# Local attention: value projections with tokens on the partitions, for two heads at once

**Trace summary.** The page is one execution under the profiler, slowest core; times in us unless marked ns, Lnnn a source line. Parts: engine busy times, 40 slices in busy tenths (PEclk is TensorE's granted clock), DMA queues, the critical chain, the costliest instruction groups (busy, mean ns, idle before and its releaser), DMA issues. The chain is left out here.

```text
span 1514.5 us, 22991 instructions
## 1 busy us (share of the span) xinstructions
PE 1326.2 (88%) x7960; PEld 1025.0 (68%) x7996; DVE 923.5 (61%) x1817; ACT 691.4 (46%) x1580; POOL 678.9 (45%) x586
## 2 busy tenths in 40 slices
PE   5799848999999999975979659889999999999898
PEld 5699733444444443455879637668889889999777
DVE  6365667766666666544956857545655545555465
ACT  3354424544445445422435224356555545555553
POOL 5556445966756756436545264453111111111153
PEclk9999958999999999985989969899999999999999
DMA  7355030000000000025244130121000000000101
GB/s 278 113 180 184 29 87 1 1 1 1 1 1 1 1 1 1 1 103 180 81 146 146 47 122 1 35 70 36 1 2 1 2 1 1 1 1 2 67 15 42
DMA packets 51272, 75.09 MB, mean 50 GB/s; under 512 B 4032, under 2 KB 42080, under 8 KB 51168
## 3 DMA queue, kind: packets, MB, share of 16 engines
q1 hardware_dynamic: 48096, 65.30, 13.1%
q0 software_dynamic: 3072, 8.39, 1.7%
HBM read 57.17 MB, written 16.52 MB: 49 GB/s over the span
## 5 line engine op out<-in xcount | busy, mean ns | idle before, releaser
L855 POOL TENSOR_TENSOR gqa_PS<-gqa_PT 128x512 f32<-128x512 f32 x128 | 160.5, 1276 | 150.2 <-ACT gqa_PT L916 92.2
L1344 POOL TENSOR_TENSOR win_E<-win_E,win_inverse 128x512 f32<-128x512 f32 x64 | 66.6, 1040 | 296.5 <-DVE win_inverse L1467 296.5
L959 DVE TENSOR_REDUCE gqa_M<-gqa_A_ps 128x2 f32<-128x1024 f32 x126 | 153.1, 1215 | 68.8 <-PE gqa_A_ps L1107 68.4
L916 ACT ACTIVATE gqa_PT<-gqa_ring 128x512 f32<-128x512 f32 x256 | 139.1, 601 | 89.6 <-PE gqa_ring L1115 83.0
L1382 ACT ACTIVATE win_E<-win_S_ps,win_negmax 128x128 f32<-128x128 f32 x256 | 90.4, 365 | 117.4 <-DVE win_negmax L1463 117.3
L1126 PE MATMUL gqa_V_ps<-gqa_PT,gqa_V 128*64 128x512 f32 x512 | 128.5, 623 | 6.2 <-DVE gqa_sumT L969 4.8
L285 POOL TENSOR_TENSOR moe_wi_l<-moe_wi_raw,moe_wi_h 128x2048 fp32r<-128x2048 f32 x16 | 74.3, 4643 | 124.8 <-ACT moe_wi_h L319 124.7
L460 DVE CAST moe_h_h<-moe_hg 128x320 fp32r<-128x320 f32 x128 | 67.0, 524 | 79.6 <-ACT moe_hg L336 79.4
L1761 POOL TENSOR_TENSOR ffn_f_l<-ffn_f,ffn_f_h 128x512 fp32r<-128x512 f32 x48 | 62.4, 1301 | 83.1 <-ACT ffn_f_h L1784 83.1
L562 PE MATMUL moe_bank<-moe_h_h,moe_wo_h 128*128 128x320 f32 x256 | 83.4, 326 | 6.9 <-DVE moe_h_l L461 6.9
L336 ACT ACTIVATE moe_hg<-moe_bank 128x320 f32<-128x320 f32 x128 | 56.0, 437 | 72.3 <-PE moe_bank L551 71.5
(11 more groups left out here) (283 smaller groups left out, 3915.0 us busy)
## 6 DMA issues: line engine op xcount, KB each, us to landing
moe_wi_raw<-in_L_ffn_wi SPq DMA_DIRECT2D x16, 1024.0 KB, 5.4
moe_wo_raw<-in_L_ffn_wo SPq DMA_DIRECT2D x16, 1024.0 KB, 8.1
moe_xg<-slots SPq DMA_DIRECT2D x16, 256.0 KB, 7.7
expert_rows<-moe_ys SPq DMA_DIRECT2D x16, 256.0 KB, 2.2
slots<-moe_h_l SPq DMA_DIRECT2D x5, 512.0 KB, 8.8
all_X<-in_L_attn_x SPq DMA_DIRECT2D x4, 512.0 KB, 5.6
win_raw<-in_L_attn_Wo SPq DMA_DIRECT2D x8, 256.0 KB, 2.9
win_raw<-in_L_attn_Wq SPq DMA_DIRECT2D x6, 256.0 KB, 2.9
```

The costliest lines, as they stand in the source:

```text
L855: nc.gpsimd.tensor_tensor(PS[:, i, f, :], PT[:, f, 2 * i, :], PT[:, f, 2 * i + 1, :], ALU.add).then_inc(s["add"], 1)
L916: nc.scalar.activation(PT[:, f, k, :], ring[:, bank_of("S", g, k, f), :], ACT.Exp, scale=SCALE).then_inc(s["ex"], 1)
L959: nc.vector.tensor_reduce(M[:, j, p, :], first_scores(g, j)[:, :, 0:L], AX.X, ALU.max).then_inc(s["mx"], 1)
L1344: nc.gpsimd.tensor_tensor(E[:, t % 2, :, :], E[:, t % 2, :, :], inverse[:, t % 2, :].unsqueeze(2).to_broadcast([P, BLK * PAIRS, KEYS]), AL ...
```

**Timings so far.**

| what | value |
|---|---|
| time, median of 3 runs | 1519.19 us (1518.78 to 1522.29) |
| the profiled execution: its time | 1516.27 us |
| the profiled execution: its span | 1514.5 us |
| mean granted TensorE clock | 0.941 of full speed |
| TensorE matmul busy in the whole span | 1326.2 us (88%) |
| VectorE, ScalarE, GpSimd busy | 923.5, 691.4, 678.9 us |

**Reference program.**

```python
H, HK, HD, WIN = (16, 4, 128, 64)
q = (x @ Wq).reshape(B, nb, WIN, HK, nrep, HD)
k = (x @ Wk).reshape(B, nb, WIN, HK, HD)
v = (x @ Wv).reshape(B, nb, WIN, HK, HD)
kcat = concatenate([k_prev, k], axis=2)
vcat = concatenate([v_prev, v], axis=2)
scores = einsum('bnqhrd,bnkhd->bnhrqk', q, kcat) * scale
scores = where(allowed, scores, NEG)
attn = softmax(scores, axis=-1)
out = einsum('bnhrqk,bnkhd->bnqhrd', attn, vcat)
return out.reshape(B, T, H * HD) @ Wo
```

**Modification.** Values of a pair of heads (0 and 1, 2 and 3) come from two jobs, `v0` and `v1`. Each has two token tiles; the tokens are the stationary operand and the value weights of both heads, 256 columns, the moving one. The result has tokens on the partitions, so the value transposes and `vT` are gone. It fills the odd blocks of `V`; the even ones (the second half of one tile and the first half of the next) are made by GpSimd with multiplications by one. Inside a tile the two windows stand in another order, so keys are laid out anew and the mask's first block is swapped. Heads have 7 and 5 jobs by turns in place of 8, the order of the weight pieces changes, and a plan table deals out the jobs.

```diff
-    per_head = ["v", "q0", "w0", "q1", "w1", "q2", "k", "q3"]
-    jobs = [("x", k) for k in range(KD)] + [(n, h) for h in range(NKV) for n in per_head]
+    per_head = [["k", "q0", "v0", "q1", "v1", "q2", "q3"], ["q0", "q1", "k", "q2", "q3"]]
+    jobs = [("x", k) for k in range(KD)] + [(n, h) for h in range(NKV) for n in per_head[h % 2]]
+    V_BUF = [0, 1, 0, 2]
+    BEGUN = first_of[1] + 1
+    PLAN = [[[], [(1, "q1")], [], [(1, "k")], [], [(1, "q2")], [(1, "q3")], [(2, "k")]],
+            [[], [(2, "q0")], [(2, "v0")], [(2, "q1")], [(2, "v1")], [(2, "q2")], [(2, "q3")], [(3, "q0")]],
+            [[], [(3, "q1")], [], [(3, "k")], [], [(3, "q2")], [(3, "q3")], [(4, "x"), (5, "x")]],
+            [[(4, "k")], [(4, "q0")], [(4, "v0")], [(4, "q1")], [(4, "v1")], [(4, "q2")], [(4, "q3")], [(5, "q0")]]]
...
-        if h + 1 < NKV:
-            cut = [0, 1, 2, 3, 4, 5, 6, 8, 8]
-            todo = [(0, KD + HEAD * (h + 1) + i) for i in range(HEAD)]
-        else:
-            cut = [1, 2, 2, 3, 5, 7, 8, 10, 10]
-            todo = [(1, i) for i in range(KD + HEAD)]
...
-        pieces = [(h, n) for h in range(NKV) for n in ("kv", "q", "o")]
+        pieces = [(h + a, n) for h in range(0, NKV, 2) for a, n in ((0, "kv"), (0, "q"), (1, "kv"), (1, "q"), (0, "o"), (1, "o"))]
...
+        def window_keys(c, h, n):
+            first, step = h % 2 * (2 * HALF_K - 1) + n // 2, HALF_K - 1 + n % 2
+            return kT[c][:, first:first + step + 1:step, :]
...
+            def values_of_even_blocks(b, h, half, c):
+
+                pool.wait_ge(s["jl"] if c else s["jh"], NJ * b + jobs.index((f"v{half}", h)) + 1)
+                step = V_BUF[h + 1] - V_BUF[h]
+                bufs = slice(V_BUF[h], V_BUF[h + 1] + 1, step)
+                n = BLK * 2 * half
+                last = n + 2 * BLK if half == 0 else n + BLK
+                done = 4 * NKV * b + 4 * h + 4 * half + 2 * c
+                for i, (part, to, of) in enumerate(((slice(0, WIN), slice(n, n + 2 * BLK, BLK), slice(n + 1, n + 2 * BLK, BLK)),
+                                                    (slice(WIN, P), slice(n + BLK, last + 1, BLK), slice(n + 1, last, BLK)))):
+                    nc.gpsimd.tensor_tensor(V[c][part, bufs, to, :], f32(V[c][part, bufs, of, :]),
+                                            ones[part, 0:1].unsqueeze(2).unsqueeze(3).to_broadcast([WIN, 2, len(range(n + 1, of.stop, BLK)), HD]), ALU.mult
+                                            ).then_inc(s["vd"], 1)
+                    pool.wait_ge(s["vd"], done + i + 1)
...
-            for i in range(2, EARLY):
-                weight_lo(i)
+            weight_lo(3)
+            pool.wait_ge(s["wlo"], 4)
+            for half in range(2):
+                for c in range(2):
+                    values_of_even_blocks(0, 0, half, c)
+            weight_lo(4)
+
+            def copies(b, h, t):
+
+                if h % 2 == 0 or t < 2 or is_last(b) and h == NKV - 1:
+                    return []
+                return [(b + (h + 1) // NKV, ((h + 1) % NKV, t - 2, c)) for c in range(2)]
...
             load_table(nc, glob, ACT.Exp)
             weight_hi(0)
-            after = {1: [1], 3: [2], 5: [3], 9: [4]}
-            for i in range(KD + HEAD):
+            weight_hi(1)
+            after = {1: [2], 4: [3], 7: [4]}
+            for i in range(BEGUN):
                 job_hi(0, i)
...
-                elif name[0] == "w":
-                    if is_first(b) and h == 0:
-                        pe.wait_ge(s["const"], 6)
-                    for j in range(NT):
-                        n = int(name[1:]) * NT + j
-                        ins = nc.tensor.transpose(bank[:, j * P:(j + 1) * P], vT[:, n * WIN:n * WIN + KEYS], ident[:, :])
+                elif name[0] == "v":
+                    if is_first(b):
+                        pe.wait_ge(s["wlo"], pieces.index((h + 1, "kv")) + 1)
+                    for j in range(2):
+                        tile = 2 * int(name[1:]) + j
+                        ins = split3(bank[:, j * 2 * HD:(j + 1) * 2 * HD], lambda a, k: xt[a][:, k, tile * P:(tile + 1) * P],
+                                     lambda c, k: w["kv"][c][:, h:h + 2, 1, k, :], KD)
...
-            def values(h, t, g):
+            def values(b, h, t, g):
+                if h % 2 == 0:
+                    pe.wait_ge(s["vd"], 4 * NKV * b + 4 * h + (4 if t < 2 else 8))
```

More of the change, by code:

```diff
@@ L1178, in window_attention_phase @@
     NEG = -1e30
-    per_head = ["v", "q0", "w0", "q1", "w1", "q2", "k", "q3"]
-    jobs = [("x", k) for k in range(KD)] + [(n, h) for h in range(NKV) for n in per_head]
+    per_head = [["k", "q0", "v0", "q1", "v1", "q2", "q3"], ["q0", "q1", "k", "q2", "q3"]]
+    jobs = [("x", k) for k in range(KD)] + [(n, h) for h in range(NKV) for n in per_head[h % 2]]
     NJ = len(jobs)
-    los = [sum(name != "v" for name, _ in jobs[:i]) for i in range(NJ + 1)]
-    NLO = los[-1]
-    HEAD = len(per_head)
-    def job_slots(h, t):
-        if h + 1 < NKV:
-            cut = [0, 1, 2, 3, 4, 5, 6, 8, 8]
-            todo = [(0, KD + HEAD * (h + 1) + i) for i in range(HEAD)]
-        else:
-            cut = [1, 2, 2, 3, 5, 7, 8, 10, 10]
-            todo = [(1, i) for i in range(KD + HEAD)]
-        first = [(1, 0)] if (h, t) == (NKV - 2, NT - 1) else []
-        return [todo[cut[2 * t]:cut[2 * t + 1]], todo[cut[2 * t + 1]:cut[2 * t + 2]] + first]
+    NLO = NJ
+    first_of = [jobs.index((per_head[h % 2][0], h)) for h in range(NKV)] + [NJ]
+    V_BUF = [0, 1, 0, 2]
+    BEGUN = first_of[1] + 1
+    PLAN = [[[], [(1, "q1")], [], [(1, "k")], [], [(1, "q2")], [(1, "q3")], [(2, "k")]],
[3 rows of a table added]
+    def job_slots(h, t):
+        return [[(n // NKV, jobs.index((name, n % NKV))) for n, name in PLAN[h][2 * t + part]] for part in range(2)]
     def back(h, t, n):
@@ L1215, in window_attention_phase @@
         xt = [mem.sb(f"xt_{c}", [P, KD, L], F32R) for c in "hl"]
-        kT = [mem.sb(f"kT_{c}", [P, 2, WIN + L], F32R) for c in "hl"]
-        vT = mem.sb("vT", [P, WIN + L], F32)
-        V = [mem.sb(f"V_{c}", [P, 2, NT * BLK, HD], F32R) for c in "hl"]
+        HALF_K = NT + 1
+        kT = [mem.sb(f"kT_{c}", [P, 4 * HALF_K - 1, WIN], F32R) for c in "hl"]
+        V = [mem.sb(f"V_{c}", [P, 3, NT * BLK, HD], F32R) for c in "hl"]
         qT = [mem.sb(f"qT_{c}", [P, 2, NT * BLK, R, WIN], F32R) for c in "hl"]
@@ L1225, in window_attention_phase @@
         inverse = mem.sb("inverse", [P, 2, BLK * PAIRS], F32)
+        ones = mem.sb("ones", [P, 1], F32)
         E = mem.sb("E", [P, 2, BLK * PAIRS, KEYS], F32)
@@ L1234, in window_attention_phase @@
         Y_ps = mem.ps("Y_ps", [P, NT, D])
-        s = {n: mem.sem(n) for n in ("whi wlo const mvs rsd xn j jh jl sc mx ex rec pn tp ph pl pv ch cl y res "
+        s = {n: mem.sem(n) for n in ("whi wlo const mvs rsd xn j jh jl sc mx ex rec pn vd tp ph pl pv ch cl y res "
                                      "met dve pool").split()}
         w_in = [mem.sem(f"w_in{i}") for i in range(2)]
-        pieces = [(h, n) for h in range(NKV) for n in ("kv", "q", "o")]
+        pieces = [(h + a, n) for h in range(0, NKV, 2) for a, n in ((0, "kv"), (0, "q"), (1, "kv"), (1, "q"), (0, "o"), (1, "o"))]
         EARLY = 5
@@ L1265, in sequences, with own_keys, own_values @@
             body(n_batch - 1)
+        def own_keys(c, h):
+            n = h % 2 * (2 * HALF_K - 1)
+            return kT[c][:, n:n + 2 * HALF_K, :].rearrange("p (q t) c -> p q t c", q=2)[:, :, 0:NT, :]
+        def window_keys(c, h, n):
+            first, step = h % 2 * (2 * HALF_K - 1) + n // 2, HALF_K - 1 + n % 2
+            return kT[c][:, first:first + step + 1:step, :]
+        def own_values(c, h, half):
+            step = V_BUF[h + 1] - V_BUF[h]
+            return V[c][:, V_BUF[h]:V_BUF[h + 1] + 1:step, BLK * 2 * half + 1:BLK * 2 * (half + 1):BLK, :]
         def is_first(b):
@@ L1312, in _ @@
             own.link(nc.gpsimd.memset(mhalf[:, :], -0.5))
+            own.link(nc.gpsimd.memset(ones[:, :], 1.0))
             for c in range(2):
                 for i in range(2):
-                    nc.gpsimd.memset(f32(kT[c][:, i, 0:WIN]), 0.0).then_inc(s["const"], 1)
-            nc.gpsimd.memset(vT[:, 0:WIN], 0.0).then_inc(s["const"], 1)
+                    nc.gpsimd.memset(f32(kT[c][:, i * (2 * HALF_K - 1) + NT, :]), 0.0).then_inc(s["const"], 1)
+            pool.wait_ge(s["const"], 4)
+            for c in range(2):
+                own.link(nc.gpsimd.memset(f32(V[c][WIN:P, :, 0, :]), 0.0))
             nc.gpsimd.tensor_copy(ident_b[:, :], ident[:, :]).then_inc(s["const"], 1)
-            for i in range(2):
+            for i in range(3):
                 weight_lo(i)
+            def values_of_even_blocks(b, h, half, c):
+                pool.wait_ge(s["jl"] if c else s["jh"], NJ * b + jobs.index((f"v{half}", h)) + 1)
+                step = V_BUF[h + 1] - V_BUF[h]
+                bufs = slice(V_BUF[h], V_BUF[h + 1] + 1, step)
[8 more added lines that the diff above has]
```

(67 more changed lines are left out.)

**Forecast.** TensorE's full queue was taken to bound the stage: about 11 us saved over 8 pairs, plus 1 for empty portions, less 1 at the start, gave 11 us less, 1508 us, range 1503 to 1514.5.

**Effect.** The kernel now needs 0.89% less time.

The changed kernel takes 1506.88 us (median of 4 runs, 1504.85 to 1510.15), the kernel before 1520.74 us beside it (1518.78 to 1522.62): a ratio of 0.9911, 95% interval 0.9886 to 0.9936, so 10 to 17 us less (13.9 us between the medians). The profiled execution took 1505.79 us with a span of 1504.1 us, where before it was 1516.27 and 1514.5 us.

The account below looks back on a forecast made before the run.

Parts of the forecast that it names:

- That TensorE bounds the stage: Changed stage: TensorE busy all 60 us of a mid-stage window, VectorE and ScalarE about 33 us, GpSimd 9.5 us.
- The price of the transposes: TensorE's queue: four value transposes hold it for 0.36 us, so dropping 16 saves 1.44 us a pair of heads.
- The price of the narrower value matmuls: TensorE's queue: 24 matmuls of 256 columns in place of 12 of 512 cost 0.06 us a pair.
- Portions that were empty: Behind the transposes: values waited for their low part by some 0.1 us a head; 1 to 2 us more gained.
- That fewer copies of ScalarE and VectorE bring nothing: Changed stage: eight jobs fewer to copy in each sequence on VectorE and ScalarE save no time.
- GpSimd's copies fit into a step: Eight copies a pair, 1.04 us each, at most 4.3 us behind one scaling, within a step of 5.6 to 7 us.
- The strongest way to a slower kernel: GpSimd's copies take twice 1.04 us, scalings come late, over 30 us given back: about 1540 us; chance of slower 0.05.
- The start: First steps: about 8 us of copies delay the first scaling to near 1005 us; TensorE idles some 4 us, 0 to 3 lost.

**Why the prediction was right, and where its terms were off.**

The main cause of the measured outcome: the value transposes left TensorE's queue, which is full in this stage. A sequence (16 steps) in the middle went from 106.0 to 101.6 us, 4.4 us less. Putting the 16 transposes of each pair of heads back into the queue of the changed kernel and nothing else made such a sequence 3.5 us longer, and twice as many made it 7.0 us longer. Over the stage's steps 4 to 60 of 64 (14 of 16 heads) the change saved 16.2 us.

- **That TensorE bounds the stage** was right. It is busy for 101.5 of 101.6 us of a middle sequence in the changed kernel.
- **The price of the transposes**, 0.36 us for four and 1.44 us a pair of heads, was too low by a fifth. Four cost 0.44 us when put back once or twice, 1.75 us a pair. The prediction took the distance from the first transpose to the next matmul for the whole price. The matmuls behind come 0.09 us late as well (four of 256 columns take 0.56 us there and 0.47 us otherwise), and eight transposes in a row hold the queue for 0.79 us: each costs 0.11 us. The price of the narrower value matmuls, 0.06 us a pair, was right: 1.43 us a job for 1.40 us, and a pair has two.
- **Portions that were empty** (steps without a projection behind the transposes), counted at 0.1 us a head: right in size, 0.11 us around such a portion when it was put back. What was not counted is where jobs stand. With the job or jobs of every head's last step in front of its transposes, among them two `x` jobs, TensorE waited 2.0 us for the second `x` job's bank in each of three sequences and the kernel took 11 us more. What the transposes leave of the gain, 4.4 - 3.5 = 0.9 us a sequence, is a remainder: plan, fewer copies and all else together, not taken apart.
- **That fewer copies of ScalarE and VectorE bring nothing** was not quite right. In the old kernel with 12 of 16 transposes left out and all copies kept, TensorE had two new waits for VectorE's low parts in sixteen steps, 0.9 us together, and the sequence gained 1.5 us, where 24 transposes at 0.11 us make 2.6 us. So taking the transposes out of the old kernel alone does not give their full price: the rest needs the new plan or the fewer copies. How it divides between these two was not measured.
- **GpSimd's copies fit into a step**: right. Two take 2.15 us at full size, 1.72 us where one is smaller; the four of a step 4.3 us, and TensorE does not wait for them in the middle (idle for 0.1 us a sequence). The strongest way to a slower kernel, copies at twice the price, did not come.
- **The start** is the term that was mis-sized. The forecast wait came: the first scaling at 1003.00 us with the whole stage 2.3 us earlier, and 4.36 us of idle time for "some 4 us". But of these "0 to 3 us lost" were counted, since the first steps hold fewer jobs and waited before too, and the first four steps became 4.6 us longer (28.4 for 23.8 us). TensorE's idle time there rose by 5.6 us (2.05 to 7.68 us), and its busy time fell by only 1.0 us (21.75 to 20.72 us) despite the fewer jobs. Part of that is the clock: the kernel with twice the transposes put back has the same 118 matmuls recorded in these steps, at full clock, and they took 18.33 us, 2.4 us less than at the changed kernel's 0.88. In that run the first scaling came 5.1 us behind the first scores instead of 7.9, and the wait for it was 1.61 us; yet the idle time of the four steps was 7.39 us, as the values of the third and fourth step waited 2.64 and 2.08 us for VectorE's low part of the attention weights, and the four steps still took 25.7 us. By these two executions the late scaling cost 2.7 us, nearly all of it through the clock, and 1.9 us stay with an earlier scaling. That fewer jobs in these steps leave less to fill the waits between scores and values would explain them; no run put jobs there to show it. With half the copies moved behind the first scaling only 1.3 us were won, as a small instruction of VectorE then stood for 2.31 us behind a subtraction of GpSimd and the clock was lower still (0.81).
- **The last layer** was not in the sum. It is unchanged, and the stretch from step 60 to the end took 119.4 instead of 116.0 us at a granted clock of 0.94 instead of 0.97. The difference stands at the end of the span: in the 5 us from 1494 us on the changed kernel's granted clock is 0.50, and the kernel before has 1.00 in its last 15 us. The five profiled executions that reached step 60 by 1391 us show 119.1 to 119.4 us, and the three that came later 116.0 to 116.2 us. Why the clock falls there is open.

16.2 us gained in the middle and 2.3 us ahead of the first scores, 4.6 and 3.3 us given back: that is the 10.5 us of the profiled pair, but for rounding. The direction and the mechanism of the forecast 11 us were right, but that the sum came so near is luck: a gain put 4 us too low (12 for 16.2) met a loss put 4 us too low (1 for 4.6), one of 3.3 us that was left out, and 2.3 us ahead of the stage that the change did not make.

**What to carry to other kernels.**

Where TensorE's queue is full, price what leaves it by the distance between starts, up to where the matmuls behind it are back at their usual distance: four transposes among matmuls show 0.36 us themselves and 0.09 us on what follows. Work that is moved to an idle engine is free only where its result is not next in a chain; look at the first steps by themselves, where it stands ahead of everything, and at the clock behind a long wait. And compare repeated stretches of the trace, not only times, when a variant changes the code's length in a loop: the jump's cost can hide the effect.

**What the runs showed of the hardware.**

**Instructions fetched again at a loop's jump.** The second and third sequence are two passes of one loop. Five of the seven programs profiled fetched instructions on the DMA queue q8 (10 packets in 115 us in the changed one) while the third sequence ran. The other two, the changed kernel with 16 transposes a pair put back and the old one with 12 of 16 left out, had none on q8 (the latter two packets on q14). With these fetches the 16 steps over the jump were 6.4 us longer than the next 16 in the kernel before, 7.0 and 5.1 us in the two profiles of the changed one (there TensorE waited up to 2.62 us for "issue", and its clock fell behind that), 1.1 us with the transposes twice; without them not at all. The Trainium skill, "Runtime: NRT & Kernel Launch", section "Instruction fetch mechanics", says that a taken branch whose target is outside the fetched window stalls for a fetch, and that blocks have 16 KiB; by that the trace agrees, with 10 packets of 0.16 MB together. Why just these two programs fetch nothing there, one longer than the changed kernel and one shorter than the kernel before, was not tested.

**VectorE behind GpSimd.** The 128x4 multiplication by a constant that took 0.17 us in the middle of the stage took 2.31 us when it started 0.08 us behind a GpSimd subtraction, and ended with it. In the changed kernel the same happened for 1.46 us (it ended at 1003.06 us, the subtraction at 1003.04 us). The Trainium skill, "SBUF — State Buffer", section "SBUF: two separate sides", calls the port pair that the two engines share an exclusive lock, which whichever starts first holds for its whole instruction; for VectorE it names operations in a mode of two ports or with two inputs in SBUF. By that rule the trace agrees, even for an instruction this small, if it ran in such a mode, which no run here shows.
